# A masked 4096 x 4096 product in front of an int4 product: weights, masks and masked products taken by left and right half of the contraction

**Profiler page.** How to read it: one execution, slowest core, us unless ns; L and a number is a source line. 1 busy time by engine, 2 the same in 40 slices (tenths; PEclk the granted TensorE clock), 3 DMA queues, 4 the chain that set the end, 5 groups by cost and what they waited for, 6 DMA issues and landing times.

```text
span 1023.9 us, 11948 instructions; the slowest of 8 cores (1015.2 to 1023.9 us)
## 1 busy us (share of the span) xinstructions
PE 928.5 (91%) x4639; PEld 435.9 (43%) x4688; DVE 658.7 (64%) x715; ACT 74.3 (7%) x81; POOL 4.6 (0%) x12
## 2 busy tenths in 40 slices
PE   0077699999999999999997999999999999999994
PEld 0033244444444444444454554444444444444442
DVE  4700577777777777787555757576665658685664
ACT  0065100000000000000000100000000000011212
POOL 0000000000000000000000000000000000000000
PEclk9999799999999999999998999999999999999997
DMA  8999988888888899888823411204140311204334
GB/s 261 325 335 328 344 257 293 302 299 306 301 291 306 296 317 326 295 296 301 178 67 37 43 31 17 27 32 42 31 42 31 37 36 11 32 31 165 165 132 197
DMA packets 30151, 183.33 MB, mean 179 GB/s; under 512 B 3344, under 2 KB 3472, under 8 KB 10640
## 3 DMA queue, kind: packets, MB, share of 16 engines
q1 hardware_dynamic: 28800, 174.08, 49.7%
q0 software_dynamic: 1152, 8.39, 8.3%
q10 hardware_dynamic: 144, 0.10, 0.1%
HBM read 190.94 MB, written 16.78 MB: 203 GB/s over the span
## 4 chain that ended last, share of the span: by engine, by line
PE 80%; DMA 14%; DVE 3%; issue 1%; ACT 1%; SPq 1%; DVEq 0%; ACTq 0%; POOLq 0%
PE ps L624 42%; PE ps L600 34%; DMA h<-xT 5%; DMA mring<-maskn 5%; DMA wring<-wt 2%; DMA mring<-pk 2%; PE ps L629 1%; DVE crbf L276 1%; PE ps L635 1%; PE ps L580 1%; DVE wbf L301 1%; PE ps L564 1%; ACT xa L499 1%; SPq L201 0%; ACT wbf L531 0%
## 5 line engine op out<-in xcount | busy, mean ns | idle before, releaser
L600 PE MATMUL ps<-xa,wbf 128*128 128x512 bf16 x1756 | 386.6, 379 | 1.9
L600 PEld LDWEIGHTS ps<-xa,wbf 128*128 128x128 bf16 x1792 | 173.9, 98 | 206.8
L624 PE MATMUL ps<-mring,h 128*128 128x512 fp8e3 x768 | 189.2, 381 | 6.1 <-DVE wbf L404 6.1
L276 DVE TENSOR_REDUCE crbf<-mring 128x64 bf16<-128x2048 int32 x64 | 145.9, 2284 | 55.0 <-DMA mring<-maskn 54.9
L624 PE MATMUL ps<-wring,h 128*128 128x512 fp8e3 x768 | 172.6, 379 | 0.0
L301 DVE TENSOR_TENSOR wbf<-wring,ps 128x2048 bf16<-128x2048 f32 x62 | 140.4, 2284 | 45.1 <-DMA wring<-wt 25.3
L394 DVE SCALAR_TENSOR_TENSOR wbf<-ps,wring 128x512 f32<-128x512 f32 x64 | 44.2, 690 | 114.1 <-PE ps L624 98.6
L624 PE MATMUL ps<-wbf,h 128*128 128x512 fp8e3 x512 | 114.7, 379 | 0.0
L624 PEld LDWEIGHTS ps<-mring,h 128*128 128x128 bf16 x768 | 74.4, 98 | 90.8 <-issue 6.9
L624 PEld LDWEIGHTS ps<-wring,h 128*128 128x128 bf16 x768 | 74.4, 98 | 88.6
L580 PE MATMUL ps<-xa,wbf 128*128 128x512 bf16 x189 | 47.9, 415 | 30.0 <-ACT xa L499 29.8
(11 more groups left out here) (54 smaller groups left out, 245.9 us busy)
## 6 DMA issues: line engine op xcount, KB each, us to landing
mring<-maskn SPq DMA_DIRECT2D x64, 1024.0 KB, 10.9
wring<-wt SPq DMA_DIRECT2D x64, 1024.0 KB, 11.5
h<-xT SPq DMA_DIRECT2D x32, 512.0 KB, 8.5
out<-wbf SPq DMA_DIRECT2D x16, 1024.0 KB, 5.8
mring<-pk POOLq DMA_DIRECT2D x8, 1024.0 KB, 12.7
wring<-scr SPq DMA_DIRECT2D x8, 256.0 KB, 3.0
wring<-bir SPq DMA_DIRECT2D x8, 256.0 KB, 3.5
wbf<-zpr SPq DMA_DIRECT2D x8, 256.0 KB, 3.9
```

The source lines that it names most:

```text
L276: e.tensor_reduce(crbf[:, o: o + 64], src, AX.X, ALU.add).then_inc(s_red, 1)
L600: mm = e.matmul(ps[k % 6][:, :], wcols(v, c), xa[:, SC * c + HW * hf: SC * c + HW * (hf + 1)], start=(ci == 0), stop=(ci == C - 1))
L624: mm = e.matmul(ps[n % 3][:, :], hw, qf[ob % 3][:, qo: qo + HW], start=(c == 0), stop=(c == C - 1))
```

**Starting point.**

| | us |
|---|---|
| measured, median of 3 | 1027.64 (1026.33 to 1028.24) |
| the profiled execution itself | 1025.6 |
| its span | 1023.9 |
| TensorE busy in the span | 928.5 (91%) |
| VectorE busy | 658.7 (64%) |
| ScalarE busy | 74.3 (7%) |

**Reference program.**

```
x = data                                              # (2, 4096, 4096) f32
block_mask = mask.reshape(128, 32, 128, 32).sum(axis=(1, 3)) > 0
w1 = weight * repeat(repeat(block_mask, 32, 0), 32, 1)  # 4096 x 4096
x = layernorm(x + x @ w1.T)
w2 = (unpack_int4(weight_packed) - zero_point) * scale  # 4096 x 4096
out = layernorm(x + x @ w2.T + bias)
```

**Change tried.** A half is now left (contraction chunks 0 to 15) or right (16 to 31), so a mask step k serves the left or the right halves of two chunks and wants two mask loads; there are 32 steps instead of 16. Only the left halves stand ahead of x (four mask loads, four weight loads, with chunk 3 among them); the right ones of chunks 0 to 2 come between x 15 and x 16. Chunks 0 to 3 have their own masked weights in h, and from chunk 4 on the masked halves go through a ring of six. TensorE takes a pair as left, left, right, right, with four banks open. The block sums now sit after 8 matmuls of a half chunk and the expand after 16. The load of the packed int4 values waits for 63 reductions instead of 64.

```diff
@@ -27,8 +27,16 @@
 TS = 132
 CS = NT * TS
 NP = 16
-EVEN = list(range(0, C, 2))
-ODD = list(range(1, C, 2))
+HB = 2048
+NSLOT = 6
+
+WORD = [(v, sd) for sd in range(2) for v in range(4)] + \
+       [(2 * t + i, sd) for t in range(2, NP) for sd in range(2) for i in range(2)]
+WPOS = {u: n for n, u in enumerate(WORD)}
+
+STEPS = [(t, sd) for sd in range(2) for t in range(2)] + \
+        [(t, sd) for t in range(2, NP) for sd in range(2)]
+SPOS = {u: k for k, u in enumerate(STEPS)}
 
 SEQ = [(ob, tt) for ob in range(6) for tt in range(NT)] + \
       [(ob, tt) for tt in range(NT) for ob in (6, 7)]
@@ -140,6 +148,7 @@
         s_z = sem("s_z")
         s_eps = sem("s_eps")
         s_mul = sem("s_mul")
+        s_lu = sem("s_lu")
         s_acc = sem("s_acc")
         s_ev = sem("s_ev")
         s_hone = sem("s_hone")
@@ -172,34 +181,36 @@
         s_fv = sem("s_fv")
         blk = E(nc.Block())
 
-        def wslot(v):
-
-            if v == 3:
-                return h, 28 * CS
-            return wbf, D * (v % 3)
+        def wslot(v, sd):
+
+            if v < 4:
+                return h, (16 + 2 * (2 * v + sd)) * CS
+            return wbf, HB * (WPOS[v, sd] % NSLOT)
 
         def wcols(v, c):
-            t, o = wslot(v)
-            o += 2048 * (c % 2) + 128 * (c // 2)
+            t, o = wslot(v, c // 16)
+            o += 128 * (c % 16)
             return t[:, o: o + 128]
 
 
         @blk.sync
         def _(e):
-            def load_mask(n):
-                t, j = n // 4, n % 4
-                r0 = 256 * t + 128 * (j // 2)
-                if n >= 3:
-                    e.wait_ge(s_red, n - 2)
-                e.dma_start(out=mring[:, 2048 * (n % 3): 2048 * (n % 3 + 1)],
-                            in_=t_mask.ap()[r0: r0 + 128, 2048 * (j % 2): 2048 * (j % 2 + 1)]
-                            ).then_inc(q_m[n % 3], 16)
+            def load_mask(k):
+                t, sd = STEPS[k]
+                for i in range(2):
+                    n = 2 * k + i
+                    r0 = 256 * t + 128 * i
+                    if n >= 3:
+                        e.wait_ge(s_red, n - 2)
+                    e.dma_start(out=mring[:, 2048 * (n % 3): 2048 * (n % 3 + 1)],
+                                in_=t_mask.ap()[r0: r0 + 128, 2048 * sd: 2048 * (sd + 1)]
+                                ).then_inc(q_m[n % 3], 16)
 
             def load_w(n):
                 if n >= 3:
                     e.wait_ge(s_mul, n - 2)
                 e.dma_start(out=wring[:, 2048 * (n % 3): 2048 * (n % 3 + 1)],
-                            in_=t_wt.ap()[n // 2, n % 2]).then_inc(q_w[n % 3], 16)
+                            in_=t_wt.ap()[WORD[n][0], WORD[n][1]]).then_inc(q_w[n % 3], 16)
 
             def load_slices(ob):
                 k = ob % 2
@@ -221,27 +232,23 @@
                     e.wait_ge(s_xc, c - XS + 1)
                 e.dma_start(out=xland(c), in_=xT_r[c]).then_inc(q_x[c % XS], 16)
 
-            for n in range(8):
-                load_mask(n)
-            for n in range(6):
+            load_mask(0)
+            load_mask(1)
+            for n in range(4):
                 load_w(n)
-            for c in range(28):
+            for c in range(16):
                 load_x(c)
-            load_w(6)
+            load_mask(2)
+            load_mask(3)
+            for n in range(4, 7):
+                load_w(n)
+            for c in range(16, C):
+                load_x(c)
             load_w(7)
-            load_mask(8)
-            load_mask(9)
-            for c in range(28, C):
-                load_x(c)
-            load_mask(10)
-            load_mask(11)
-            for n in range(8, 12):
-                load_w(n)
-            for t in range(3, NP):
-                for n in range(4 * t, 4 * t + 4):
-                    load_mask(n)
-                for n in range(4 * t, 4 * t + 4):
-                    load_w(n)
+            for k in range(4, 2 * NP):
+                load_mask(k)
+                load_w(2 * k)
+                load_w(2 * k + 1)
             for ob in range(NB):
                 load_slices(ob)
             for tt in range(NT):
@@ -257,7 +264,7 @@
         def _(e):
             for ob in range(NB):
                 if ob == 0:
-                    e.wait_ge(s_red, 64)
+                    e.wait_ge(s_red, 63)
                 else:
                     e.wait_ge(s_qs, ob)
                 e.dma_start(out=pk8, in_=t_pk.ap()[ob]).then_inc(q_pk, 16)
@@ -265,45 +272,47 @@
 
         @blk.vector
         def _(e):
-            def reduce_mask(n):
-                t, j = n // 4, n % 4
-                if t >= 2:
-                    e.wait_ge(s_bs, t - 1)
-                e.wait_ge(q_m[n % 3], 16 * (n // 3 + 1))
-                src = bass.AP(mring, 2048 * (n % 3), [[6144, 128], [32, 64], [1, 32]])
-                o = 128 * ((2 * t + j // 2) % 4) + 64 * (j % 2)
-                with nc.allow_low_precision(reason="int 0/1 sums <= 1024 exact in bf16"):
-                    e.tensor_reduce(crbf[:, o: o + 64], src, AX.X, ALU.add).then_inc(s_red, 1)
-
-            def block_mask(t):
-                e.wait_ge(s_bs, t + 1)
-                if t >= 2:
-                    e.wait_ge(s_eps, t - 1)
-                if t == 0:
+            def reduce_mask(k):
+                if k >= 2:
+                    e.wait_ge(s_bs, k - 1)
+                for n in (2 * k, 2 * k + 1):
+                    e.wait_ge(q_m[n % 3], 16 * (n // 3 + 1))
+                    src = bass.AP(mring, 2048 * (n % 3), [[6144, 128], [32, 64], [1, 32]])
+                    o = 128 * (n % 4)
+                    with nc.allow_low_precision(reason="int 0/1 sums <= 1024 exact in bf16"):
+                        e.tensor_reduce(crbf[:, o: o + 64], src, AX.X, ALU.add).then_inc(s_red, 1)
+
+            def block_mask(k):
+                e.wait_ge(s_bs, k + 1)
+                if k >= 2:
+                    e.wait_ge(s_eps, k - 1)
+                if k == 0:
                     e.wait_ge(q_cst, 16)
-                k = t % 2
+                o = 128 * (k % 2)
                 e.scalar_tensor_tensor(
-                    zb[:, 128 * k: 128 * (k + 1)].rearrange("p (a b) -> p a b", b=8),
-                    bass.AP(ps[6 + k], 0, [[HW, 128], [0, 16], [1, 8]]), 0.0,
+                    zb[:, o: o + 128].rearrange("p (a b) -> p a b", b=8),
+                    bass.AP(ps[6 + k % 2], 0, [[HW, 128], [0, 16], [1, 8]]), 0.0,
                     dmask.rearrange("p (a b) -> p a b", b=8),
                     ALU.is_gt, ALU.mult).then_inc(s_z, 1)
 
-            def mult(v):
-                for par in range(2):
-                    n = 2 * v + par
-                    e.wait_ge(q_w[n % 3], 16 * (n // 3 + 1))
-                    if par == 0:
-                        e.wait_ge(s_eps, v // 2 + 1)
-                        if v >= 4:
-                            e.wait_ge(s_acc, 2 * (v - 3) + 2)
-                    t, o = wslot(v)
-                    o += 2048 * par
-                    e.tensor_tensor(
-                        t[:, o: o + 2048].rearrange("p (a b c) -> p a b c", b=8, c=16),
-                        wring[:, 2048 * (n % 3): 2048 * (n % 3 + 1)].rearrange(
-                            "p (a b c) -> p a b c", b=8, c=16),
-                        bass.AP(ps[6 + (v // 2) % 2], 0, [[HW, 128], [8, 16], [1, 8], [0, 16]]),
-                        ALU.mult).then_inc(s_mul, 1)
+            def mult(v, sd):
+                n = WPOS[v, sd]
+                k = SPOS[v // 2, sd]
+                e.wait_ge(s_eps, k + 1)
+                if v >= 4 and n - NSLOT >= 8:
+                    v0, sd0 = WORD[n - NSLOT]
+                    if sd0 == 0:
+                        e.wait_ge(s_lu, v0 - 2)
+                    else:
+                        e.wait_ge(s_acc, 2 * v0 + 2)
+                e.wait_ge(q_w[n % 3], 16 * (n // 3 + 1))
+                t, o = wslot(v, sd)
+                e.tensor_tensor(
+                    t[:, o: o + HB].rearrange("p (a b c) -> p a b c", b=8, c=16),
+                    wring[:, 2048 * (n % 3): 2048 * (n % 3 + 1)].rearrange(
+                        "p (a b c) -> p a b c", b=8, c=16),
+                    bass.AP(ps[6 + k % 2], 0, [[HW, 128], [8, 16], [1, 8], [0, 16]]),
+                    ALU.mult).then_inc(s_mul, 1)
 
             def evict(v):
                 for hf in range(2):
@@ -426,39 +435,40 @@
 
             e.memset(ones[:], 1.0).then_inc(s_one, 1)
             e.memset(epsc[:], 1e-5).then_inc(s_one, 1)
-            for n in range(5):
-                reduce_mask(n)
+            e.memset(crbf[:], 0.0).then_inc(s_one, 1)
+            e.wait_ge(s_one, 3)
+            reduce_mask(0)
+            reduce_mask(1)
             block_mask(0)
-            for n in range(5, 8):
-                reduce_mask(n)
-            mult(0)
+            mult(0, 0)
             block_mask(1)
-            mult(1)
-            mult(2)
-            mult(3)
-            reduce_mask(8)
-            reduce_mask(9)
```

(127 more changed lines are left out.)

**Effect.**

| | before | after |
|---|---|---|
| measured, median of 5 | 1027.24 (1026.33 to 1028.24) | 1022.15 (1021.2 to 1023.66) |
| the profiled execution's span | 1023.9 | 1020.4 |
| TensorE busy in the span | 928.5 (91%) | 935.2 (92%) |
| VectorE busy | 658.7 (64%) | 657.8 (64%) |

A forecast was written before the change was run, and what follows sets the result against it. The prediction took DMA to bound the first product until chunks 0 to 2 are done, then TensorE. 12 + 3 - 8.4 - 2.5 - 1 made it about 3 us faster: 1024.5 us, between 1014 and 1034.

The forecast's parts named there:

- the leading term: Start of the first product: the last x lands earlier, a gain of 12 us.
- a wait in every pair of chunks: First product behind the start: TensorE waits for VectorE some 0.6 us in each of 14 pairs, a loss of 8.4 us.
- the late packed load: End of the first product: the packed load comes later against the last matmul, a loss of perhaps 1 us.
- the burst of matmuls behind the last x: Start of the first product: the burst of 8.2 us behind the last x shrinks to about 3.
- a weight load that would hold up x: Start: the first weight load (w3) holds up x until the first product of mask and weight is made; 2 us off.
- the term of the bytes: Start: the last x has 31 MiB through it instead of 34, a gain of 9.6 us at 329 GB/s.
- TensorE's start at 37.5 instead of 57.0 us: Start: TensorE begins some 20 us earlier, but this comes back as a pause before x 16, so not counted.
- the old idle time: First product: TensorE's earlier idle time, some 3 us in all, goes; a gain.
- The first pairs: First product, first pairs: their masks land late, a loss of perhaps 2.5 us more.

**Why the prediction was right, and which of its terms were not.**

**The main cause.** The kernel is 5.1 us faster because the last piece of x has 31 MiB of loads through it instead of 34, worth 10.5 us, of which 5.4 are lost again at the start of the second product, where TensorE waits for VectorE. Both numbers are from runs. With 3 MiB of weights and masks put back ahead of the last four x, the changed kernel took 1032.6 instead of 1022.15 us. With the last two evictions moved ahead of the sum tree (VectorE's additions over the unpacked int4 values), it took 1016.7. The prediction of 1024.5, in the range 1014 to 1034, had the direction and the leading term. Behind the start it had two terms wrong in opposite directions: 8.4 us for a wait in every pair of chunks, which never came, and 1 us for the late packed load, which cost 5.4. That they largely cancelled is luck.

**The start: the gain as forecast, two of its three terms wrong.** The prediction counted 3 MiB at 329 GB/s (9.6 us), added about 5 because the burst of matmuls behind the last x would shrink from 8.2 to 3 us, and took off 2 for a weight load that would hold up x. It made that 12; its terms as written give 12.8. It had taken a landing at 110.4 us for that of the last x. It was that of the first of the last four, as ScalarE's casts show, one for each piece of x. Before:

```profile
110.47 1.04 ACT L499 CAST xa<-h 128x1024 bf16<-128x1024 f32 x1 [12.93 <-DMA h<-xT]
...
114.88 1.04 ACT L499 CAST xa<-h 128x1024 bf16<-128x1024 f32 x1 [0.37 <-DMA h<-xT]
```

After:

```profile
104.95 1.05 ACT L509 CAST xa<-h 128x1024 bf16<-128x1024 f32 x1 [0.18 <-DMA h<-xT]
...
107.53 8.79 PE L579 MATMUL ps<-xa,h 128*128 128x512 bf16 x40
```

So the last x came 9.9 us earlier on the slowest core and 9.6 on the average of eight: the term of the bytes. From its cast to the first matmul of chunk 3 it took 4.9 us before and 2.6 after, 2.3 less (1.7 on average), not 5. And nothing of the 2 us for a blocked load shows: up to the last x the DMA moved 315 GB/s before (0 to 115 us) and 316 after (0 to 105 us). One term was some 3 us too high, the other 2 too strict, and the sum was right by luck: chunk 3 begins 12.3 us earlier on the slowest core and 11.4 on average.

It was right not to count TensorE's start at 37.5 instead of 57.0 us: with that early start kept and the 3 MiB put back, chunk 3 began at 117.9 again. The DMA engines were full up to the last x (share 0.99 to 1.01 from 25 to 100 us), and TensorE's early start only came back as later pauses.

**Fewer bytes ahead of x did nothing by themselves.** The old kernel with nothing but its loads reordered, x complete before the weights and masks of chunk 3, took 1.0008 (0.9998 to 1.0018) of its time. Its last x came 11 us earlier, but VectorE's next work needed two weight halves and two masks more before it came to the eviction that TensorE waited for (12.9 us). In the changed kernel, chunk 3's left half is multiplied before x is complete, and the eviction of chunk 0 stands ahead of the late loads. The prediction didn't say this. Whether the split in left and right is needed for the gain, or the eviction of chunk 0 ahead of the late loads would do with even and odd halves too, isn't shown.

**VectorE's chain between an expand and the next block sums: the wait never came.** Block sums and expand are the two small TensorE products that spread the block mask. The prediction had 12.8 us of VectorE work and hand-overs between them against 12.2 of TensorE, a wait of 0.6 in each of 14 pairs, 8.4 in all. Measured: none in the steady part (TensorE busy 50.00 of 50 us from 200 to 300). One such chain in the steady part of the changed kernel:

```profile
231.02 0.22 PE L564 MATMUL ps<-zb,cst_s 128*128 128x128 bf16 x1
...
231.49 2.29 DVE L310 TENSOR_TENSOR wbf<-wring,ps 128x2048 bf16<-128x2048 f32 x1 [1.58 <-PE ps L564]
233.69 2.48 DVE L322 TENSOR_TENSOR h<-ps,xa 128x512 bf16<-128x512 f32 x4
...
236.09 2.28 DVE L310 TENSOR_TENSOR wbf<-wring,ps 128x2048 bf16<-128x2048 f32 x1
238.28 4.47 DVE L283 TENSOR_REDUCE crbf<-mring 128x64 bf16<-128x2048 int32 x2
...
243.16 0.19 PE L556 MATMUL ps<-cst_s,crbf 128*128 128x8 bf16 x2
```

From the expand to the end of the reductions it is 11.7 us, and with 0.2 for the hand-over 12.0, against 12.1 until TensorE wants the block sums. That is 0.8 under the forecast. Some 0.6 of it is work, 11.3 instead of 11.9: the prediction had multiplied mean durations, and those overlap. A multiplication of 2.29 us is followed by the next operation 2.20 after its start, and four evictions of 0.68 take 2.48 together, not 2.7. The other 0.2 are the hand-overs. The Trainium skill, VectorE: DVE Perf Modes (section The DRAIN you can't avoid), says that an operation waits for the pipeline of the one before to empty, but that one that isn't held starts earlier; this trace agrees with the latter, by 0.09 us for the 2.29 us operations. The whole period of a pair is 27.84 us after and 27.74 before (a core without waits), so the finer mask steps cost 0.1 us a pair. There is little room: VectorE is done about 0.1 us before it is needed. With the old idle time gone, which the prediction put at 3 us and which was about 2 on the slowest core (404.3 us against 402.2 on a core without waits), the part of the first product behind chunk 3's start became 1.2 us longer. The prediction's terms had made it 7.9 longer.

**The first pairs.** The waits for the first two late mask steps, put at 2.5 us, are 0.76 and 0.65.

**The start of the second product: put at 1 us, measured 5.4.** The prediction had the packed load come later against the end of the first product, at 1 us. With the two evictions ahead of the tree, which takes most of the wait away, the changed kernel took 1016.7 instead of 1022.15 us, while the same move in the kernel before gave 1.0002 (0.9992 to 1.0012). This is where the prediction fell short: it saw that the load comes later, but didn't add up what follows it. The load waits for the 63rd mask reduction; in the finer mask steps that one belongs to the last pair, 21.3 us before the end of the first product instead of 35.4. Behind the issue stand 17.7 us to the first unpacking and 9.8 of VectorE work until the first matmul, 27.5 in all: 6.2 too much, which is the wait of 6.25. I first held TensorE's earlier arrival to be the reason, and that was wrong. With the 3 MiB put back TensorE arrived 10 us later and waited 5.6 us all the same; and the old kernel with nothing but its packed load held back, to 20.1 us before that end, took 1.010 (1.0082 to 1.0118) of its time and waited 7.1 us.

**The lower clock behind the wait.** The matmuls behind it ran at a lower clock (0.58 of full speed from 520 to 525 us), and yet nothing of that is left at the end. In the profiled executions, four cores get their packed values late in the changed kernel, and four do with the evictions moved. With the move these cores begin the second product 4.5 us earlier on average (515.0 instead of 519.4), and their spans are 4.5 shorter (1014.4 instead of 1018.9). A later wait for VectorE gives the loss back: 3.1 to 4.0 us on these cores behind the long wait, 4.3 to 5.4 without it.

**What stays open.** Why the packed values land late on four cores and not on the others isn't shown. The changed kernel with its packed load issued earlier wasn't run.

**What to carry to other kernels.**

In a stage bound by DMA, count the bytes ahead of the last piece that it needs, and then ask what the other engines' program order needs next: both decide, and the first alone gave nothing here. Where the order of a pipeline is changed, follow each load that is released by a counter in it, down to the stage after: issue to landing, plus all work that stands in front of the first use, against the time left. For a chain of short operations take start-to-start distances from the time line instead of multiplying mean durations.

**What the runs showed of the hardware that was not expected.**

The load of packed values through GpSimd's queue, 1 MiB written, took 17.3 us from issue to landing in the old kernel with this load held back, where only three loads of 256 KB had been issued in the 2.2 us before it; from 510 to 520 us the DMA engines' share was 1.04 and then 0.84 while they moved 84 to 85 GB/s. In the changed kernel it took 17.6. That is about twice the 8.6 and 8.9 us of SyncE's weight and mask loads of 1 MiB (medians over the changed kernel).

After the wait of 6.3 us the granted clock was 0.58 from 520 to 525 us, near the lower of the two levels (1.2 of 2.4 GHz), and 1.00 from 525 on. After a wait of 1.6 us, in the kernel with the evictions moved, it was 1.00 from 520 to 530 us. The Trainium skill, TensorE: Matmul & The Clock Gate (section HAM oscillation — how this bites in real kernels), tells of a clock that falls when TensorE waits for data; the trace agrees for the wait of 6.3 us.

The cores differ by more in the changed kernel (1008.2 to 1020.4 us) than before (1015.2 to 1023.9). On four of them the first unpacking begins 16.2 to 17.7 us behind the issue of the packed load, and they wait 4.7 to 6.3 us at the second product. On the others it begins 13.2 to 13.6 us behind it, and they wait 1.7 to 2.1.
